# A windowed-attention and feed-forward kernel on eight cores: fp32 matmuls in place of three fp32r products of halves

## The chip, the cores and the metric

The kernel runs on the eight cores of one Trainium2 chip as one program; no core talks to another. Each core computes one half of one of the four sequences, with a halo in front of it. The metric is the device time in microseconds (us) of the slowest core, the median of several executions. The engines of a core are called as in the profile: PE (TensorE, matmuls; PEld its weight loads), DVE (VectorE), ACT (ScalarE), POOL (GpSimd) and SP (the queue that issues DMAs).

## The reference, cut to what matters

An attention without softmax with a group norm stands ahead of it (the prologue here), a layer norm at the end. Between them are six layers, each a windowed attention and a gated feed-forward:

```python
def attn_layer(x, Wqkv, qs, ksc, Wo):            # 16 heads of 64, D = 128, window 32
    q, k, v = heads(split(x @ Wqkv, 3))           # Wqkv: 128 x 3072
    q, k = l2norm(q) * qs, l2norm(k) * ksc        # then rotary embedding on q and k
    out = local_attention(q, k, v)                # softmax over the own and the last window
    return out.reshape(b, n, INNER) @ Wo
def ffn_layer(x, g, bln, W1, b1, W2, b2):
    a, gate = split(layernorm(x, g, bln) @ W1 + b1, 2)      # W1: 128 x 682
    return a * gelu(gate) @ W2 + b2
for i in range(DEPTH):                            # DEPTH = 6
    x = attn_layer(shift_tokens(x), ...) + x
    x = ffn_layer(shift_tokens(x), ...) + x
```

Everything is fp32. The products that the change touches are `x @ Wqkv` and `layernorm(x) @ W1`.

## The kernel before

**Tiling.** A core holds 640 tokens, five tiles of 128, as the columns of X (features on partitions). A unit is one quad of four heads on one tile: 6 layers x 5 tiles x 4 quads = 120 units. All engines run one loop over slots n, written out by hand and kept in step by semaphores; there is no scheduler. In slot n unit n is at its first stage and older units are at later ones (the lags: K_LAG 1, V_LAG and QT_LAG 2, S_LAG 3, MAX_LAG and EXP_LAG 4, PT_LAG and O_LAG 6, Y_LAG 7). A layer has 20 slots; below they are numbered 0 to 19 within a layer. The feed-forward of a layer goes in three chunks (tiles 0 and 1, 2 and 3, 4): its stages lie on five slots each, 15 to 19 of the layer, 3 to 7 and 7 to 11 of the next.

**One slot.** PE multiplies the tile's window with the q and k weights of the quad into the one bank QK_PS (512 columns), then transposes older probabilities (L1081), transposes q and k (L1094), makes scores (L1108), the v product of unit n-2 (256 columns), the output projection (L1129) and probabilities times v (L1143). ACT squares QK_PS (L871), copies transposed matrices to SBUF (L901, L910, L911), does the exponentials (L922) and copies v (L861). DVE adds masks and takes maxima (L626), sums the squares (L604), adds rotary parts (L668), and multiplies QK_PS by the rotary table (L690, L694), after which it signals rot_done. The next q,k product waits for rot_done, since it writes the same bank. POOL does the inverse square roots (L777), a rotary sum, and divides the probabilities.

**The products in halves.** A product of the layers is made of three fp32r matmuls: rounded window by rounded weights, rounded window by the weights' remainder, the window's remainder by rounded weights (`split_product`, L990; `up`, L1019). For this the halves are made beforehand. DVE casts Wqkv for the next layer in 12 pieces (`round_weights`, L419, in the slots of ROUND_SLOTS), POOL subtracts (`split_weights`, L727, in those of SPLIT_SLOTS). DVE casts and subtracts W1 (`round_w1`, `split_w1`, slots 2 and 6) and each tile's window (`window`, L503, in slots 2, 7, 10, 14 and 19, one step ahead of `sum_squares` and one behind the rotary sum). Of the normalized feed-forward input ACT writes fxn_hi and fxn (`scale_normal`, L839), and DVE subtracts (L681).

**Weights and queues.** SP issues all DMAs in the order of its code. Per unit it copies v into vs (`copy_values`, three DMAs, behind v_kept); at unit 17 of a layer it loads Wqkv of the layer after next (`load_quads`, L317), which waits for w_split. ACT's `keep_v` waits for the copies of a unit two before its own, as raw is a ring. Plain fp32 products stand in the kernel too: the prologue's (L951, L957, L970) and the second feed-forward product `down` (L1048), each of which the trace shows as two MATMUL instructions; a transpose is one, an fp32r product one.

Of the kernel before, what the change touches and what calls it, by code (L numbers as in the profile page):

```python
# [8 lines left out]
F32R = mybir.dt.float32r  # L9
ALU = mybir.AluOpType  # L10
# [73 lines left out]
def kernel_program(nc, x, wkv_t, bkv, wq_t, bq, gn_w, gn_b, wo_t, bo,  # L84
                   Wqkv, q_scale, k_scale, Wo, ln_g, ln_b, W1, b1, W2, b2,
                   rotary, band, ident_dram, block_in, seam_in, out):
    with ExitStack() as ctx:
# [6 lines left out]
        def sems(names):  # L94
# [58 lines left out]
        w1 = sb("w1", [P, 2 * HID])  # L153
        w1_hi = sb("w1_hi", [P, 2, 2 * HID], F32R)
        w1_lo = sb("w1_lo", [P, 2, 2 * HID], F32R)
# [4 lines left out]
        xw = sb("xw", [P, 2, 2, P], F32R)  # L160
# [24 lines left out]
        fxn_hi = sb("fxn_hi", [P, FT], F32R)  # L185
        fxn_lo = sb("fxn_lo", [P, FT], F32R)
# [12 lines left out]
        tables_set, w_high, w_split, xw_high, xw_ready, w1_high, w1_split = sems(  # L199
            "tables_set w_high w_split xw_high xw_ready w1_high w1_split")  # L200
# [15 lines left out]
        ft_done, fstat_done, faggr_done, eps_done, frs_done, fnorm_done, fback_done, fhigh_done, fsplit_done = sems(  # L216
            "ft_done fstat_done faggr_done eps_done frs_done fnorm_done fback_done fhigh_done fsplit_done")
# [13 lines left out]
        PIECES = QUADS * 3  # L231

        ROUND_SLOTS = (2, 2, 5, 6, 9, 9, 12, 13, 14, 14, 17, 17)
        SPLIT_SLOTS = (6, 6, 6, 6, 10, 10, 14, 15, 18, 18, 18, 18)

        W1_SLOTS = (2, 6)
# [3 lines left out]

        def pieces(n, slots):
            return [divmod(i, 3) for i, slot in enumerate(slots) if slot == n % UL]
# [52 lines left out]
        def _(sp):  # L295
# [39 lines left out]
            def load_feed_forward(l):  # L335
                wait(sp, w1_split, l)
                wait(sp, x_ready, (l - 1) * NCH)
                for dst, src in (
                    (w1[:], W1[l]),
# [48 lines left out]
        def _(dve):  # L388
# [30 lines left out]
            def round_weights(l, j, s):  # L419

                dve.wait_ge(wqkv_in[j], (l + 1) * 16)
                wait(dve, v_done, (l - 1) * UL)
# [812 lines left out]
```

## Time and profile before

| | us |
|---|---|
| median of three timed runs | 709.12 |
| lowest and highest | 705.62, 713.1 |
| span of the slowest core in the profiled execution | 704.0 |
| spans of the eight cores | 696.9 to 704.0 |
| busy on the slowest core: DVE, PE, ACT, POOL | 618.8, 587.1, 551.3, 532.4 |
| TensorE's mean granted clock, over the cores | 0.940 to 0.952 of 2.4 GHz |

The span runs from a core's first instruction to its last; a timed run has some more around it. The profiled execution has no other time of its own than this span. A busy time counts an instruction from start to end, so overlapping ones are counted once and a busy PE may still be waiting for weights. Times in rows are us from the span's start.

### The profile page before, as it was taken

The page shows a single profiled execution, that of the slowest core. Times are in us where ns is not written, and L with a number is a line of the kernel's source. Part 1 is how long each engine was busy: PE and PEld are TensorE (multiplying, and loading weights), DVE is VectorE, ACT ScalarE, POOL GpSimd, SP SyncE. Part 2 cuts the span into 40 slices and gives each one's busy share as a digit, 9 for nine tenths or more (in the row PEclk, how much of TensorE's full clock was granted, in tenths as well). Part 3 has the DMA queues.
Part 4 walks back from the last instruction along what each step waited for, and adds up shares of the span by engine and source line. Part 5 has one row for each costly group of instructions (what it writes and reads, how often), then busy time and mean ns, then how long its engine had stood idle before and what let it go on. Part 6 is the DMA issues. An engine that isn't in the chain of part 4 may idle for free. (4 is left out here: it accounts for less than half of the span.)

```text
span 704.0 us, 19522 instructions; the slowest of 8 cores (696.9 to 704.0 us)
## 1 busy us (share of the span) xinstructions
PE 587.1 (83%) x6588; PEld 476.6 (68%) x6588; DVE 618.8 (88%) x2538; ACT 551.3 (78%) x1761; POOL 532.4 (76%) x593
## 2 busy tenths in 40 slices
PE   6447888899888899888899888899898899889884
PEld 6235666777766777766777766777776778777763
DVE  4688899999999999999999899999999989899845
ACT  1226778889878888878988888888888889889881
POOL 1557899788879788879888789788879788779621
PEclk9757899999999999999999999999999999999996
DMA  6501121241211241211241211241211211111100
GB/s 179 160 27 44 51 64 45 67 125 46 55 45 38 67 136 47 60 38 42 65 136 47 49 49 41 67 135 47 57 47 41 69 38 46 32 39 47 35 25 19
DMA packets 65623, 43.42 MB, mean 62 GB/s; under 512 B 22262, under 2 KB 64628, under 8 KB 65524
## 3 DMA queue, kind: packets, MB, share of 16 engines
q1 hardware_dynamic: 65524, 42.18, 22.8%
q8 instruction: 53, 0.87, 0.5%
q14 instruction: 46, 0.38, 0.2%
HBM read 18.23 MB, written 0.33 MB: 26 GB/s over the span
## 5 line engine op out<-in xcount | busy, mean ns | idle before, releaser
L993 PE MATMUL bank<-wqkv_hi,xw 128*128 128x512 f32 x480 | 185.6, 398 | 82.0 <-DVE rot_memory L694 75.5
L922 ACT ACTIVATE probs<-scores,nbias,rnorm 128x96 f32<-128x96 f32 x480 | 218.3, 464 | 6.1 <-DVE nbias L646 5.6
L777 POOL TENSOR_TENSOR rnorm<-sumsq,half_neg 128x8 f32<-128x8 f32 x120 | 201.5, 1679 | 0.0
L993 PEld LDWEIGHTS bank<-wqkv_hi,xw 128*128 128x128 f32 x480 | 93.1, 194 | 120.6 <-issue 59.2
L755 POOL TENSOR_TENSOR probs<-probs,rsum 128x384 f32<-128x384 f32 x120 | 101.7, 847 | 94.9 <-DVE rsum L609 94.2
L871 ACT ACTIVATE square<-bank 128x512 f32<-128x512 f32 x120 | 71.7, 598 | 92.7 <-PE bank L993 91.9
L768 POOL TENSOR_TENSOR rot_memory<-rot_memory 128x256 f32<-128x256 f32 x120 | 91.1, 759 | 9.0 <-DVE rot_memory L694 8.9
L604 DVE TENSOR_REDUCE sumsq<-square 128x8 f32<-128x512 f32 x120 | 82.0, 683 | 16.3 <-ACT square L871 14.2
L922 ACT ACTIVATION_READ_ACCUMULATOR probs<-scores,nbias,rnorm 128x1 f32 x480 | 94.6, 197 | 0.0
L626 DVE CUSTOM_DVE_ANT_0 scores<-bank,masks 128x96 f32<-128x96 f32 x480 | 91.4, 245 | 1.8 <-PE bank L1108 1.8
L694 DVE TENSOR_TENSOR rot_memory<-bank,tables 128x256 f32<-128x256 f32 x240 | 89.2, 413 | 0.0
L993 PE MATMUL bank<-wqkv_lo,xw 128*128 128x512 f32 x240 | 84.0, 350 | 0.0
L690 DVE TENSOR_TENSOR rot_memory<-bank,tables 128x512 f32<-128x512 f32 x120 | 82.0, 684 | 0.9
L785 POOL TENSOR_TENSOR rot_memory<-rot_memory,rnorm 128x256 f32<-128x256 f32 x120 | 76.6, 638 | 8.2
L1143 PE MATMUL bank<-pT,vs_memory 96*64 96x64 f32 x1920 | 82.5, 228 | 0.0
L1094 PE MATMUL bank<-ident,rot_memory 128*128 128x128 f32 x480 | 76.8, 285 | 0.9 <-DVE oT L597 0.6
L1081 PE MATMUL bank<-ident,probs 128*96 128x128 f32 x480 | 75.4, 281 | 2.4 <-issue 1.4
L1143 PEld LDWEIGHTS bank<-pT,vs_memory 96*64 96x64 f32 x1920 | 65.9, 138 | 14.7 <-issue 0.4
L1129 PE MATMUL bank<-oT,wo 128*128 128x128 f32 x480 | 73.6, 276 | 0.9 <-ACT oT L866 0.9
L901 ACT ACTIVATE pT<-bank 96x512 f32<-96x512 f32 x120 | 70.3, 586 | 4.2 <-PE bank L1081 4.2
L1108 PE MATMUL bank<-k_sb,q_sb 64*64 64x96 f32 x1920 | 69.2, 261 | 3.6 <-DVE rowmax L626 3.1
L1081 PEld LDWEIGHTS bank<-ident,probs 128*96 128x96 f32 x480 | 56.3, 130 | 16.7 <-issue 7.6
(107 smaller groups left out, 1192.4 us busy)
## 6 DMA issues: line engine op xcount, KB each, us to landing
vs_memory<-raw_memory SPq DMA_DIRECT2D x120, 96.0 KB, 2.0
wqkv<-in_Wqkv SPq DMA_DIRECT2D x24, 384.0 KB, 6.7
vs_memory<-raw_memory SPq DMA_DIRECT2D x120, 64.0 KB, 2.0
wo<-in_Wo SPq DMA_DIRECT2D x6, 512.0 KB, 5.3
vs_memory<-raw_memory SPq DMA_DIRECT2D x96, 32.0 KB, 1.9
w<-in_W SPq DMA_DIRECT2D x6, 341.0 KB
w<-in_W SPq DMA_DIRECT2D x6, 128.0 KB
vs_memory<-k_sb SPq DMA_DIRECT2D x24, 32.0 KB, 2.0
```

The source lines that it names most:

```text
L604: dve.tensor_reduce(sumsq[:, r, 0, :], square[:], AX.X, ALU.add).then_inc(ssq_done, 1)
L626: last = dve.tensor_tensor_reduce(scores[:, r, h, :], S_PS[h % 2][:, (h // 2) * GK:(h // 2 + 1) * GK], masks[:, t, :], 1.0, -3e38, ALU.add ...
L690: dve.tensor_tensor(cos_sin[:, 0], heads, tab[:, :, 0, None, :].broadcast_to([P, 2, QH, DH]), ALU.mult)
L694: last = dve.tensor_tensor(cos_sin[:, 1, :, :, there], heads[:, :, :, here], tab[:, :, 1, None, here].broadcast_to([P, 2, QH, HALF]), ALU. ...
L755: pool.tensor_tensor(probs[:, r], probs[:, r], rsum[:, r, :, None].broadcast_to([P, QH, GK]), ALU.mult).then_inc(probs_done, 1)
L768: pool.tensor_tensor(k_cos, k_cos, k_sin, ALU.add).then_inc(ksum_done, 1)
L777: pool.tensor_tensor(rnorm[:, u % NORM_RING, :], sumsq[:, r, 1, :], half_neg[:, 0:2 * QH], ALU.pow).then_inc(rnorm_done, 1)
L922: last = act.activation(probs[:, u % PROB_RING, h, :], scores[:, u % SCORE_RING, h, :], ACT.Exp, bias=nbias[:, u % SCORE_RING, h:h + 1], s ...
L993: last = pe.matmul(dst, xw[:, g % 2, part, :], w[:, l % 2, j, columns].rearrange("p a n -> p (a n)"), start=(i == 0), stop=(i == 2))
L1081: last = pe.transpose(VP_PS[0:GK, h * P:h * P + P], probs[:, u % PROB_RING, h, :], ident[:])
L1094: last = pe.transpose(QO_PS[:, c * P:c * P + P], rot[:, u % ROT_RING, 0, 2 * c:2 * c + 2].rearrange("p h d -> p (h d)"), ident[:])
L1143: last = pe.matmul(QO_PS[64 * side:64 * side + 64, c * P + g * GQ:c * P + (g + 1) * GQ], vs[:, u % V_RING, g, h * DH:(h + 1) * DH], pT[:, ...
```

## The change

The q, k and v products and the first feed-forward product become one plain fp32 matmul each (`project`, and `part` in `up`). All casts and subtractions, their buffers and their semaphores go. X and fxn are read by PE as they are, so the waits for the layer's input (a_x, x_ready, x_seam) move from DVE's window step to PE. The freed SBUF holds Wqkv and W1 twice, by the parity of the layer; the loads wait for v_done, or for the loads before, in place of the split. ACT writes fxn alone.

```diff
-        wqkv = sb("wqkv", [P, QUADS, 3, QC])
-        wqkv_hi = sb("wqkv_hi", [P, 2, QUADS, 3, QC], F32R)
-        wqkv_lo = sb("wqkv_lo", [P, 2, QUADS, 3, QC], F32R)
+        wqkv = sb("wqkv", [P, 2, QUADS, 3, QC])
...
                 for j in range(QUADS):
 
-                    if l > 0:
-                        sp.wait_ge(w_split, (l - 1) * PIECES + (j + 1) * 3)
-                    sp.dma_start(wqkv[:, j], Wqkv[l].rearrange(
+                    if l > 1:
+                        sp.wait_ge(v_done, (l - 1) * UL - QUADS + j + 1)
+                    sp.dma_start(wqkv[:, l % 2, j], Wqkv[l].rearrange(
...
-                wait(sp, w1_split, l)
                 wait(sp, x_ready, (l - 1) * NCH)
+                wait(sp, ffn_in, l * NFFN * 16)
...
-            def split_product(dst, g, l, j, columns):
-
-                for i, (part, w) in enumerate(((0, wqkv_hi), (0, wqkv_lo), (1, wqkv_hi))):
-                    last = pe.matmul(dst, xw[:, g % 2, part, :],
-                                     w[:, l % 2, j, columns].rearrange("p a n -> p (a n)"),
-                                     start=(i == 0), stop=(i == 2))
-                return last
+            def project(dst, l, t, j, columns):
+
+                return pe.matmul(dst, X[:, WIN + t * P:WIN + (t + 1) * P],
+                                 wqkv[:, l % 2, j, columns].rearrange("p a n -> p (a n)"), start=True, stop=True)
...
                 def part(dst, c, cn):
-                    for i, (w, side) in enumerate(((w1_hi, fxn_hi), (w1_lo, fxn_hi), (w1_hi, fxn_lo))):
-                        last = pe.matmul(dst[0:cn], w[:, l % 2, c:c + cn], side[:, 0:n], start=(i == 0), stop=(i == 2))
-                    return last
+                    return pe.matmul(dst[0:cn], w1[:, l % 2, c:c + cn], fxn[:, 0:n], start=True, stop=True)
...
                     if j == 0:
-                        pe.wait_ge(xw_ready, u // QUADS + 1)
+                        if l == 0:
+                            pe.wait_ge(a_x, 1 if t == 0 else 2)
+                        else:
+                            pe.wait_ge(x_ready, (l - 1) * NCH + chunk_of_tile(t) + 1)
+                        pe.wait_ge(x_seam, l + 1)
                     if t == 0:
-                        pe.wait_ge(w_split, l * PIECES + (j + 1) * 3)
+                        pe.wait_ge(wqkv_in[j], (l + 1) * 16)
```

On DVE, in slot 7 of a middle layer, before the change (X<-bank is the residual of a feed-forward chunk, xw the window's halves, rot_memory holds the rotary products):

```order
L604 TENSOR_REDUCE sumsq<-square 128x8
L562 SCALAR_TENSOR_TENSOR X<-bank,fcols,Y 64x256 x2
L609 RECIPROCAL rsum<-rowsum 128x4
L646 SCALAR_TENSOR_TENSOR nbias<-rowmax,rnorm 128x4
L515 CAST xw<-X 128x128
L668 TENSOR_TENSOR rot_memory<-rot_memory 128x256
L518 TENSOR_TENSOR xw<-X,xw 128x128
L676 TENSOR_SCALAR sumsq<-sumsq 128x8
L690 TENSOR_TENSOR rot_memory<-bank,tables 128x512
L694 TENSOR_TENSOR rot_memory<-bank,tables 128x8x32 x2
```

and the same place of the same layer after it:

```order
L545 TENSOR_REDUCE sumsq<-square 128x8
L503 SCALAR_TENSOR_TENSOR X<-bank,fcols,Y 64x256 x2
L550 RECIPROCAL rsum<-rowsum 128x4
L587 SCALAR_TENSOR_TENSOR nbias<-rowmax,rnorm 128x4
L605 TENSOR_TENSOR rot_memory<-rot_memory 128x256
L611 TENSOR_SCALAR sumsq<-sumsq 128x8
L619 TENSOR_TENSOR rot_memory<-bank,tables 128x512
L623 TENSOR_TENSOR rot_memory<-bank,tables 128x8x32 x2
```

The window's cast and subtraction are gone from between the residual and the rotary products that free QK_PS; the other instructions stand in their old order.

On ACT, from slot 17 into slot 18 of a middle layer, before (square<-bank is the square of QK_PS, fxn the normalized feed-forward input, gate the gelu):

```order
L871 ACTIVATE square<-bank 128x512
L844 ACTIVATE fxn_hi<-bank,fcols 128x256
L901 ACTIVATE pT<-bank 96x512
L844 ACTIVATE fxn<-bank,fcols 128x256
L910 ACTIVATE q_sb<-bank 128x256
L911 ACTIVATE k_sb<-bank 128x2x128
L922 ACTIVATE probs,rowsum<-scores,nbias,rnorm 128x96 x4
L861 ACTIVATE raw_memory<-bank 128x256
L853 ACT_TABLE_LOAD
L853 ACTIVATE gate<-bank,fcols 128x256 x2
L871 ACTIVATE square<-bank 128x512
```

and after:

```order
L773 ACTIVATE square<-bank 128x512
L801 ACTIVATE pT<-bank 96x512
L748 ACTIVATE fxn<-bank,fcols 128x256
L808 ACTIVATE q_sb<-bank 128x256
L809 ACTIVATE k_sb<-bank 128x2x128
L820 ACTIVATE probs,rowsum<-scores,nbias,rnorm 128x96 x4
L763 ACTIVATE raw_memory<-bank 128x256
L755 ACT_TABLE_LOAD
L755 ACTIVATE gate<-bank,fcols 128x256 x2
L773 ACTIVATE square<-bank 128x512
```

The first of two activations of the feed-forward input is gone, and pT stands directly behind the square.

## Rows read from the trace of the kernel before

**Rows 1.** The page's head: span of the slowest core and of the eight.
```profile
span 704.0 us, 19522 instructions; the slowest of 8 cores (696.9 to 704.0 us)
```

**Rows 2.** Stretch: length; busy us (count) of PE, PEld, DVE, ACT, POOL; clock; DMA.
```profile
457.40:562.00 104.60, 91.76 (x1082) 75.55 (x1082) 98.90 (x408) 90.16 (x290) 87.10 (x96) 0.98 0.25 65
```

**Rows 3.** Timeline, slot 0: start us, us, engine, line, instruction, [idle before].
```profile
352.37 0.47 PE L993 MATMUL bank<-wqkv_hi,xw 128*128 128x512 f32 x1 [2.15 <-DVE rot_memory L694]
...
352.68 0.39 PE L993 MATMUL bank<-wqkv_lo,xw 128*128 128x512 f32 x1
...
352.91 0.40 PE L993 MATMUL bank<-wqkv_hi,xw 128*128 128x512 f32 x1
...
353.34 0.60 ACT L871 ACTIVATE square<-bank 128x512 f32<-128x512 f32 x1 [2.20 <-PE bank L993]
...
353.97 0.69 DVE L604 TENSOR_REDUCE sumsq<-square 128x8 f32<-128x512 f32 x1 [0.41 <-ACT square L871]
...
355.58 0.74 DVE L694 TENSOR_TENSOR rot_memory<-bank,tables 128x256 f32<-128x256 f32 x2
...
356.47 0.47 PE L993 MATMUL bank<-wqkv_hi,xw 128*128 128x512 f32 x1 [0.19 <-DVE rot_memory L694]
```

**Rows 4.** Timeline of PE, plain fp32 products of the prologue.
```profile
14.84 1.02 PE L957 MATMUL bank<-raw_memory,wq_sb 128*128 128x512 f32 x2
15.70 0.38 PE L963 MATMUL bank<-rot_memory 128*128 128x128 f32 x2
...
20.38 1.12 PE L970 MATMUL bank<-vs_memory,state 128*128 128x512 f32 x2 [1.87 <-DVE state L455]
```

**Rows 5.** Timeline of PE, slot 17 into 18; second feed-forward product (slot 19).
```profile
333.90 0.50 PE L993 MATMUL bank<-wqkv_hi,xw 128*128 128x512 f32 x1 [0.40 <-DVE rot_memory L694]
...
336.48 0.38 PE L993 MATMUL bank<-wqkv_hi,xw 128*128 128x256 f32 x1
...
336.93 0.61 PE L1129 MATMUL bank<-oT,wo 128*128 128x128 f32 x4
...
338.09 0.39 PE L1025 MATMUL bank<-fxn_hi,w_hi 128*128 128x256 f32 x1
...
338.91 0.39 PE L993 MATMUL bank<-wqkv_hi,xw 128*128 128x512 f32 x1
...
345.79 1.46 PE L1048 MATMUL bank<-hidden,w 128*128 128x256 f32 x6
```

**Rows 6.** DVE by line, part of the removed work: xcount, busy us, mean ns.
```profile
L423 DVE CAST wqkv_hi<-wqkv 128x256 fp32r<-128x256 f32 x72 | 29.1, 437 | 3.1 <-DMA wqkv<-in_Wqkv 3.1
...
L433 DVE TENSOR_TENSOR w_lo<-w,w_hi 128x682 fp32r<-128x682 f32 x6 | 5.5, 919 | 0.0
L681 DVE TENSOR_TENSOR fxn_lo<-fxn,fxn_hi 128x256 fp32r<-128x256 f32 x12 | 5.1, 425 | 4.2 <-ACT fxn L844 4.2
```

**Rows 7.** Timeline of ACT, slot 17 into 18.
```profile
335.39 0.56 ACT L844 ACTIVATE fxn_hi<-bank,fcols 128x256 fp32r<-128x256 f32 x1
335.83 0.59 ACT L901 ACTIVATE pT<-bank 96x512 f32<-96x512 f32 x1
...
341.52 0.60 ACT L871 ACTIVATE square<-bank 128x512 f32<-128x512 f32 x1
```

**Rows 8.** Slots, cut at ends of the rotary products; columns of rows 2.
```profile
533.40:539.19 5.79, 4.37 (x52) 3.39 (x52) 5.71 (x24) 4.50 (x16) 5.36 (x7) 1.00 0.14 37
637.87:642.30 4.43, 4.31 (x52) 3.40 (x52) 4.12 (x19) 4.12 (x17) 4.04 (x5) 1.00 0.17 44
554.67:561.97 7.30, 5.25 (x56) 4.34 (x56) 7.13 (x26) 5.84 (x22) 5.16 (x7) 1.00 0.21 38
657.59:663.94 6.35, 5.31 (x57) 4.44 (x58) 6.20 (x23) 5.79 (x22) 3.90 (x4) 1.00 0.13 32
138.90:143.69 4.79, 4.64 (x34) 3.75 (x34) 3.66 (x17) 2.48 (x7) 3.73 (x4) 0.65 0.61 157
```

**Rows 9.** DMA issues of the page: xcount, KB each, median us to landing.
```profile
vs_memory<-raw_memory SPq DMA_DIRECT2D x120, 96.0 KB, 2.0
```

More of the change, by code:

```diff
@@ L449, in _ @@
                                   bkv_sb[:, None, :].broadcast_to([P, 2, 2 * D]), ALU.add).then_inc(a_kv, 1)
-            for s in range(3):
-                round_weights(0, 0, s)
             dve.wait_ge(consts_in, NCONST * 16)
@@ L455, in _ @@
             dve.tensor_tensor(state[:], bank[6][:, 0:P], block[:, 0, :], ALU.mult).then_inc(a_state, 1)
-            for j in range(1, QUADS):
-                for s in range(3):
-                    round_weights(0, j, s)
             dve.wait_ge(a_mean_ps, 1)
@@ L652, in _ @@
                         invert_sums(n)
-                next_window = n < UNITS - QUADS and j_now == (
-                    WINDOW_SLOTS[(n // QUADS + 1) % TILES] if n >= QUADS else QUADS - 1)
                 if (f := chunk(n, 3)) is not None:
@@ L659, in _ @@
                     gated(f, 1)
-                if next_window:
-                    window(n // QUADS + 1, 0)
                 if not squares_first(n):
@@ L676, in _ @@
                     dve.tensor_scalar(sumsq[:, r, 1, :], sumsq[:, r, 0, :], 1e-24, None, ALU.max).then_inc(floor_done, 1)
-                if (f := chunk(n, 2)) is not None:
-                    w = chunk_columns(f)[1] * P
-                    dve.wait_ge(fhigh_done, f + 1)
-                    dve.tensor_tensor(fxn_lo[:, 0:w], fxn[:, 0:w], fxn_hi[:, 0:w],
-                                      ALU.subtract).then_inc(fsplit_done, 1)
                 if (u := unit(n, 0)) is not None:
@@ L843, in scale_normal @@
                 act.wait_ge(fback_done, f + 1)
-                done = act.activation(dst[:, 0:w], f_ps(f)[1][:, 0:w], ACT.Identity, scale=fcols[:, l % 2, 0:1],
-                                      bias=fcols[:, l % 2, 1:2])
-                if dst is fxn:
-                    done.then_inc(fhigh_done, 1)
+                act.activation(fxn[:, 0:w], f_ps(f)[1][:, 0:w], ACT.Identity, scale=fcols[:, l % 2, 0:1],
+                               bias=fcols[:, l % 2, 1:2]).then_inc(fscaled_done, 1)
             def gelu(f, k):
@@ L896, in _ @@
                     take_squares(n)
-                if n < UNITS and (f := chunk(n, 2)) is not None:
-                    scale_normal(f, fxn_hi)
                 if (u := unit(n, PT_LAG)) is not None:
@@ L902, in _ @@
                 if (f := chunk(n, 2)) is not None:
-                    if n >= UNITS:
-                        scale_normal(f, fxn_hi)
-                    scale_normal(f, fxn)
+                    scale_normal(f)
                 if (u := unit(n, QT_LAG)) is not None:
@@ L1119, in _ @@
                         wait(pe, v_kept, u)
[L1120 removed]
+                    project(VP_PS[:, 0:QC], l, t, j, slice(2, 3)).then_inc(v_done, 1)
                 if (u := unit(n, Y_LAG)) is not None:
```

90 lines of the change are left out of this document (12 added, 78 removed).

## Prediction

> **What bounds the kernel now.** I read the page's span first, then the busy time of each engine over one whole layer, then one ordinary slot instruction by instruction, and last the slots that are longer than that. The slowest core spans 704.0 us [rows 1]; the three timed runs lie at 705.62 to 713.1 us, median 709.12, so about 5 us lie around the span. I make the sum against the span and carry those 5 us over unchanged; this kernel's runs spread by about 1%, so 1% is what a measurement can tell from no change.
>
> In a steady layer of 104.6 us VectorE (DVE) is busy 98.9 us, TensorE (PE) 91.8, ScalarE (ACT) 90.2, GpSimd (POOL) 87.1 [rows 2]. No single engine is full; a layer is 20 slots (one per unit, numbered 0 to 19 here), and different things end different slots.
>
> An ordinary slot (0 of a layer) takes 4.10 us from one q,k product to the next, 352.37 to 356.47 [rows 3]. It is a ring: the three passes into QK_PS run from 352.37 to 353.31, ACT's square ends at 353.94, DVE reduces it from 353.97, and its last rotary product reads QK_PS until 356.32; only then may PE overwrite the bank. DVE sat idle 0.41 us before the reduction, waiting for ACT's square. So here the product itself is on the path, and anything that lengthens it lengthens the slot.
>
> Other slots are led by DVE's own work. Slot 15 takes 5.79 us in a middle layer, with DVE busy 5.71, and 4.43 us in the last layer, where nothing is rounded for a next layer (and no rotary table is made) [rows 8]. Slot 19 takes 7.30 us in a middle layer and 6.35 in the last, which has no next window to round and subtract [rows 8]. These pairs show, on the chip, what the slots are worth without part of the work that the change removes.
>
> A third kind (5 with 6, 9 with 10, 17 with 18) is led by ACT: the square of the second slot, at 341.52, comes behind the two gelu and their table load, although the q,k product, begun at 338.91 [rows 5], was over within the next 0.96 us.
>
> **The change part by part.** *The q,k product.* Before: three passes of 512 columns, the second and third 0.23 us apart; from first start to last end 0.94 us [rows 3]. After: one plain fp32 matmul, which the trace of the prologue shows as two instructions. Two of them take 1.12 us from start to end when PE had been waiting [rows 4]; back to back, two occupy 15.70 - 14.84 = 0.86 us, 0.43 a pass. On the ring that is 1.12 against 0.94 to 0.96 (first start to 353.31, or up to that from one slot to another): I take +0.17 us a slot. As PE time it is 0.86 and a weight load of 0.1 against three times 0.23 and the same load: +0.17 again.
>
> The Trainium skill ("TensorE: Matmul & The Clock Gate", section "Back-to-back issue gap") gives columns / 2.4 + 2.5 ns at full clock, an estimate of 0.216 us for 512 columns. The three rounded passes agree with it roughly (0.23); the plain pass took 0.43, so here the measurement decides, and the result by the rule is among the rivals.
>
> *The v product.* Before 336.48 to 336.93, 0.45 us [rows 5]. A plain pass of 256 columns takes (1.46 - 0.38)/5 = 0.216 us from the second feed-forward product, whose six passes stand in one row; for the last I take 0.38, the length that a 256-column pass has in the same rows [rows 5]. Two of them and about 0.1 us of weight load are 0.53: +0.08 on PE, not on the ring.
>
> *The feed-forward product.* Six passes of 256 columns, two products, take 0.82 us from 338.09 to 338.91 [rows 5]; four plain ones take 0.86, or 0.96 with the load: +0.09, six times a layer. The third chunk has 128 columns; it loses a third of its passes, and I set that against the others: 0 for all. PE's time a layer grows by 20 x 0.25, 5 us, from 91.8 to about 97: it will be the fullest engine.
>
> *DVE.* The casts of the layer weights cost 72 x 0.437 us [rows 6], 4 to 5 us a layer; the window's cast and subtraction, the W1 cast and subtraction (0.92 us each for the latter [rows 6]) and the fxn subtraction (0.43 [rows 6]) make it about 11 us of busy time a layer. Only what stands in a DVE-led slot counts. Slot by slot, for a steady layer: slot 15: -1.1 (the pair gives 1.36, of which about 0.3 is a rotary table that stays). Slots 3, 13, 14, 16: -0.85 (W1 cast and two weight casts, down to the ring), -0.2, -0.25, -0.15. Slot 19: -0.85 (the pair gives 0.95, less the seam column that the last layer lacks). Slot 7 carries the W1 subtraction and a window: -1.7. Slot 11 carries a table and no window: 0. Sum -5.1.
>
> *ACT.* One activation of 0.56 us goes, fxn_hi at 335.39, which held up pT at 335.83 by 0.44 [rows 7]. pT must also wait for PE, now 0.17 later, so each ACT-led pair gains 0.27: -0.8 for three. In two of the pairs DVE's tail shortens too, by the casts and GpSimd's weight subtractions that fall on them: -0.5 and -0.7. Sum -2.0. In the first slot of each pair the fxn subtraction, which waited for ACT, goes as well; but PE then arrives late at the second slot and ACT decides it, so I count no more.
>
> *What gets worse.* Five ring slots (0, 1, 4, 8, 12) pay 0.17: +0.85; slot 2 loses a window's subtraction and stays. In slots 19, 7 and 11 PE will be late: from slot 17 to the end of 18 it gathers 2 x 0.25 for q,k and v and 0.3 for the first product, 0.8 us, while the ACT pair ends 0.27 earlier; part of it goes into the wait for the bank in which PE used to stand. Between 0 and 0.8 each; I take 0.2, near the low end, since DVE leads these slots: +0.6.
>
> *GpSimd and the queues.* GpSimd, 87.1 us of the layer, loses all its weight subtractions; they are on no path except by the pairs above: 0 more. On SP the loads of Wqkv now wait for v_done instead of w_split; the last quad waits for the v product of slot 21, and the copies of v for units 18 and 19 stand behind it. They go out up to one slot later, and need 2.0 us to land [rows 9]; ACT's keep_v of two slots later waits for the first of them. Between 0 and 0.5 us, four times; I take 0.
>
> A steady layer: -5.1 - 2.0 + 0.85 + 0.6 = -5.65 us, four times: -23. The first layer has no feed-forward slots before 17 but the same rounding, and some five slots at the lower clock, where a fourth stream of 512 columns at 1.2 GHz costs 0.43 each: -4. The last layer has nothing rounded for a successor; W1 (slots 3 and 7), a window and fxn go, the ring slots pay: -0.5. The prologue loses the first window's two instructions and pays one longer product at the lower clock, under half a us each: 0. The last feed-forward chunk, on which nothing else lies, loses fxn_hi and fxn_lo (0.56 and 0.43 at 256 columns [rows 6, 7], less at its 128) and a third of its 18 passes: -2. Sum -31.5, rounded to -30, as the slots' gains are read from pairs that differ in more than one thing.
>
> *The clock.* In the steady layer the mean granted clock is 0.98 [rows 2], so some 4 of 104.6 us lie at the lower level (1.2 GHz). Falls come behind slots 11 and 19, in which PE stands still for 7.30 - 5.25 = 2.05 us [rows 8]; the slot after one took 4.79 instead of 4.10 us [rows 8], at 0.65 of the clock. That wait shrinks to about 1 us. With about one fall a layer at 0.7 us for the slot and up to as much again for the next, all gone would give -8, none 0, and each that stays costs some 0.3 more; I take -2.
>
> Sum: -32 us, span 672, time 709.1 - 32 = 677 us. Bounds: PE's new load of about 97 us a layer allows at most -7.8 a layer, some -45 in all (664); if PE's thinner margin (below) costs 0.2 us in each of 12 short slots a layer, -18 is left (691).
>
> **The rivals.**
> 1. *PE becomes the engine that all wait for.* In a dense slot it needs 338.09 - 333.90 = 4.19 us from the q,k product to the first feed-forward product [rows 5], some 0.2 of it two transposes that an ordinary slot lacks; with +0.25 that is 4.22, against a ring of 4.27. Any wait inside the slot now shows. For it: the margin of 0.05. Against it: probs, pT and k are ready as much later as PE asks later. At 0.2 us a short slot: 691.
> 2. *More is gained*: no fall of the clock is left and the DVE-led slots come down to the ring: 667.
> 3. *Slower: the clock stays low.* PE's products have more columns to stream, so they lose more at the lower level: q,k +0.86 and v +0.43, 1.3 us a slot over the ring of 4.27. If PE ran half of the 120 slots so, that is 78 us against a gain of 32: 755. It decides from some 25 slots on (30 for 1% slower). Against it: 1.00 stands in every slot row but the one after a fall [rows 8], and PE will stand still less. The Trainium skill (the same page, section "Seeing it yourself") says that a sustained dense load on several cores can hold a die at 13/16 of the clock; an estimate by that is 97/0.81 = 119 us a layer, about 780 in all. No run here shows that level.
> 4. *Plain passes at the rate of rounded ones*: 0.43 less on the ring than in rows 4, in five slots of six layers, 13 us: 664. The prologue's passes are of the same shape at clock 1.00, so it has almost no chance. It is also what the gap of the Trainium skill, named above, comes to.
>
> **How the numbers follow.** Forecast (about 669 to 687) 0.68; PE-bound 0.15, and 0.04 of that beyond -1%, where waits of 0.4 us a slot eat the gain; more gained 0.12; slower by the clock 0.04; rival 4 0.01. Faster by over 1%: 0.68 + 0.11 + 0.12 + 0.01 = 0.92; same 0.04; slower 0.04. The range holds the forecast, both PE bounds and the larger gain: 662 to 693.
>
> **What would show it.** Right: the plain q,k product is two passes 0.43 us apart; an ordinary slot reads 4.27; slot 15 about 4.6, slot 19 about 6.7, a steady layer about 99 us; PE busiest, at about 97% of a layer; DVE near 87 us. Wrong: ordinary slots at 4.5 or more with PE waiting inside them for probs, pT or vs; a granted clock well below 0.95; or ACT waiting at keep_v for a copy in slot 2 of a layer.

## The result, and the profile after

The changed kernel takes 669.7 us (median of four runs, 669.35 to 678.42); the kernel before, run beside it, takes 709.69 (705.62 to 713.1). The ratio is 0.9472, with a 95% interval of 0.9403 to 0.9541. The prediction was 677, its range 662 to 693.

The head of the page and the granted clock of the 40 slices, for the changed kernel:

```profile
span 668.0 us, 18479 instructions; the slowest of 8 cores (664.3 to 668.0 us)
PE 605.3 (91%) x6240; PEld 445.7 (67%) x6240; DVE 561.9 (84%) x2376; ACT 542.2 (81%) x1743; POOL 475.2 (71%) x521
...
PEclk8857999999999999999999999999999999999996
```

The slowest core's span went from 704.0 [rows 1] to 668.0 us. In place of DVE, PE is now the busiest engine, and from the fifth slice to the last but one every slice shows a clock of 0.9 or more.

A steady layer and single slots after the change, core 2. The columns are length; busy us (count) of PE, PEld, DVE, ACT, POOL; clock; DMA. The rows are layer 3 (counting from 0), slots 3, 13, 15 and 19 of that layer, and slots 0 and 7 of the next:

```profile
331.86:431.15 99.29, 94.60 (x1024) 70.58 (x1024) 89.94 (x381) 88.75 (x287) 77.97 (x84) 1.00 0.26 69
344.65:349.30 4.65, 4.54 (x52) 3.24 (x50) 4.11 (x19) 4.33 (x17) 3.99 (x5) 1.00 0.19 45
396.18:400.38 4.20, 4.18 (x50) 3.04 (x48) 3.99 (x20) 3.68 (x14) 3.33 (x5) 1.00 0.18 47
404.74:409.47 4.73, 4.55 (x50) 3.24 (x50) 4.65 (x20) 4.32 (x17) 4.45 (x6) 1.00 0.16 42
424.72:431.15 6.43, 5.56 (x60) 4.19 (x56) 6.28 (x24) 6.29 (x22) 3.97 (x4) 1.00 0.23 39
431.15:435.41 4.26, 4.12 (x48) 3.04 (x48) 3.65 (x17) 2.98 (x11) 3.69 (x4) 1.00 0.41 118
464.11:470.41 6.30, 5.89 (x61) 4.33 (x57) 5.88 (x21) 6.29 (x23) 3.89 (x4) 1.00 0.13 33
```

Against [rows 2] the layer is 5.3 us shorter, PE does 2.8 us more in it and DVE 9.0 less, and the clock is 1.00 instead of 0.98. Slot 15 went from 5.79 to 4.73 and slot 19 from 7.30 to 6.43 [rows 8]. In slot 13 PE is busy for 4.18 of 4.20 us; what ends that slot is looked at below. In slot 19 PE now stands still for 0.87 us, where it stood for 2.05 [rows 8].

The ring of an ordinary slot (0), in the timeline after, with the v product that follows:

```profile
431.29 1.10 PE L890 MATMUL bank<-wqkv,X 128*128 128x512 f32 x2 [1.01 <-DVE rot_memory L623]
...
432.43 0.60 ACT L773 ACTIVATE square<-bank 128x512 f32<-128x512 f32 x1 [1.40 <-PE bank L890]
...
433.06 0.69 DVE L545 TENSOR_REDUCE sumsq<-square 128x8 f32<-128x512 f32 x1 [0.57 <-ACT square L773]
...
433.68 0.70 PE L890 MATMUL bank<-wqkv,X 128*128 128x256 f32 x2
...
434.22 0.61 PE L1026 MATMUL bank<-oT,wo 128*128 128x128 f32 x4
...
434.67 0.74 DVE L623 TENSOR_TENSOR rot_memory<-bank,tables 128x256 f32<-128x256 f32 x2
...
435.55 0.67 PE L890 MATMUL bank<-wqkv,X 128*128 128x512 f32 x1
```

The q,k product takes 1.10 us from start to end (0.94 before, [rows 3]), DVE waits 0.57 us for the square instead of 0.41, and from one product to the next there are 4.26 us instead of 4.10. The v product holds PE for 434.22 - 433.68 = 0.54 us.

Slot 13, in which PE hardly stands still, ends on the same ring:

```profile
399.64 0.74 DVE L623 TENSOR_TENSOR rot_memory<-bank,tables 128x256 f32<-128x256 f32 x2
399.73 0.69 PE L1040 MATMUL bank<-pT,vs_memory 96*64 96x64 f32 x16
400.44 0.70 PE L890 MATMUL bank<-wqkv,X 128*128 128x512 f32 x1
```

The last rotary product frees the bank at 399.64 + 0.74 = 400.38, and the next q,k product starts 0.06 us behind it; in slot 0, where PE had been waiting, it starts 0.14 behind (434.67 + 0.74 = 435.41, then 435.55). That is why slots 5, 9, 13 and 17 take 4.20 and not 4.26. PE's own work fills them almost; experiment 8 measures by how much it does not.

**Where the time came from.** Cutting every core's trace at the ends of the rotary products gives the length of each layer and slot, and the clock records give the falls (to 0.5 of the clock, the level of 1.2 GHz; each is counted in the layer in which it starts). Over the eight cores the kernel before had 6.62 falls a core in layers 1 to 5, 53 in all; the changed one has 0.38, three in all. What a fall costs shows in one core of the kernel before, in layers with none, with one, and with two of which the second lasts twice as long (core 5, layers 1, 2 and 4, columns as above):

```profile
135.31:239.27 103.96, 90.14 (x1082) 74.25 (x1082) 98.15 (x408) 89.90 (x290) 87.57 (x96) 1.00 0.25 66
239.27:345.01 105.74, 91.68 (x1082) 75.41 (x1082) 98.44 (x409) 90.21 (x290) 87.10 (x96) 0.98 0.24 65
450.71:558.37 107.66, 94.22 (x1082) 77.47 (x1082) 98.23 (x409) 90.55 (x290) 86.92 (x96) 0.95 0.24 63
```

In the first of them slot 18 took 5.91 us where 35 of the 40 layers 1 to 5 of that kernel's cores have 6.32, so I take 103.96 + 0.41 = 104.37 for its layer without a fall. With that the mean over the eight cores splits so:

| | predicted, us | measured, us |
|---|---|---|
| four steady layers without falls | -22.6 | 4 x (99.24 - 104.37) = -20.5 |
| falls, layers 1 to 5 | -2 | -6.6 |
| first layer | -4 | 99.75 to 95.81: -3.9 |
| last layer | -0.5 | 99.35 to 98.57: -0.8 |
| ahead of the first layer | 0 | 37.2 to 35.3: -1.9 |
| behind the last rotary product | -2 | 40.1 to 38.5: -1.6 |
| all | -32 | -35.3 |

(The prediction prints -31.5 for a sum of four terms that is -29.5, goes on with -30, and comes to -32 with the clock's -2; its terms as they stand here add up to -31.1.) The median of the runs fell by 40, some 4 more than the slowest core's span; the runs spread by 1%, and I do not split that rest. In a few executions the cores of one die run longer at a lower mean clock (in one of the kernel before four cores took 714.1 to 715.6 us at 0.81 to 0.82, the other four 699.3 to 704.0 at 0.94 to 0.95); medians and ranges below include them, ratios do not.

### The profile page after: what moved, and what is told of

It reads as the page before. It is cut to its first block, busy times and chain, and to the rows that moved or that the text cites. A ratio compares the mean times of both kernels' runs of the same rounds, so it can differ in the third digit from the quotient of the medians.

```text
span 668.0 us, 18479 instructions; the slowest of 8 cores (664.3 to 668.0 us)
## 1 busy us (share of the span) xinstructions
PE 605.3 (91%) x6240; PEld 445.7 (67%) x6240; DVE 561.9 (84%) x2376; ACT 542.2 (81%) x1743; POOL 475.2 (71%) x521
## 4 chain that ended last, share of the span: by engine, by line
PE 43%; DVE 32%; ACT 15%; issue 5%; DMA 3%; SPq 1%; POOL 1%; POOLq 0%; ACTq 0%
PE bank L890 18%; DVE rot_memory L623 5%; DVE sumsq L545 5%; ACT probs L820 5%; DVE rot_memory L619 5%; PE bank L1040 4%; PE bank L978 4%; PE bank L1005 4%; PE bank L991 3%; PE bank L1026 3%; PE bank L919 3%; DVE rot_memory L605 3%; ACT square L773 3%; DVE sumsq L611 3%; DVE scores L567 2%
## 5 line engine op out<-in xcount | busy, mean ns | idle before, releaser
L890 PE MATMUL bank<-wqkv,X 128*128 128x512 f32 x480 | 220.5, 542 | 35.7 <-DVE rot_memory L623 28.5
L684 POOL TENSOR_TENSOR rnorm<-sumsq,half_neg 128x8 f32<-128x8 f32 x120 | 199.3, 1661 | 0.0
L890 PEld LDWEIGHTS bank<-wqkv,X 128*128 128x128 f32 x480 | 74.9, 192 | 69.2 <-issue 34.2
L675 POOL TENSOR_TENSOR rot_memory<-rot_memory 128x256 f32<-128x256 f32 x120 | 89.2, 743 | 28.1 <-DVE rot_memory L623 28.1
L692 POOL TENSOR_TENSOR rot_memory<-rot_memory,rnorm 128x256 f32<-128x256 f32 x120 | 74.2, 618 | 8.2
L1026 PEld LDWEIGHTS bank<-oT,wo 128*128 128x128 f32 x480 | 72.1, 191 | 7.5 <-ACT oT L768 1.4
L978 PE MATMUL bank<-ident,probs 128*96 128x128 f32 x480 | 72.6, 274 | 2.4 <-issue 1.3
L991 PE MATMUL bank<-ident,rot_memory 128*128 128x128 f32 x480 | 73.8, 277 | 0.0
```

What stands on the lines that cost most here:

```text
L684: pool.tensor_tensor(rnorm[:, u % NORM_RING, :], sumsq[:, r, 1, :], half_neg[:, 0:2 * QH], ALU.pow).then_inc(rnorm_done, 1)
L890: return pe.matmul(dst, X[:, WIN + t * P:WIN + (t + 1) * P], wqkv[:, l % 2, j, columns].rearrange("p a n -> p (a n)"), start=True, stop=True)
L978: last = pe.transpose(VP_PS[0:GK, h * P:h * P + P], probs[:, u % PROB_RING, h, :], ident[:])
L1026: last = pe.matmul(Y_PS[:, 0:P], wo[:, l % 2, 2 * j + c, :], oT[:, u % O_RING, c * P:c * P + P], start=(j == 0 and c == 0), stop=(j == QUA ...
```

## The experiments

All times stand against runs of the kernel before on the same chip (medians 707.3 to 709.7). "Layer" is a layer without a fall of the clock, "falls" the mean number a core has in layers 1 to 5.

| kernel | median, us (lowest to highest) | ratio, 95% interval | layer, us | falls |
|---|---|---|---|---|
| before | 709.69 (705.62 to 713.1) | 1 | 104.37 | 6.62 |
| changed | 669.7 (669.35 to 678.42) | 0.9472 [0.9403, 0.9541] | 99.24 | 0.38 |
| casts_back | 673.35 (672.76 to 678.23) | 0.9531 [0.9492, 0.9569] | 100.0 | 0.25 |
| casts_pool_back | 677.25 (675.08 to 683.7) | 0.9575 [0.9514, 0.9635] | 100.14 | 0.25 |
| ff_halves_back | 678.0 (677.96 to 680.27) | 0.9592 [0.9563, 0.9621] | 100.7 | 0 |
| window_back | 689.59 (684.04 to 697.87) | 0.9719 [0.9643, 0.9794] | 101.5 | 2.5 |
| all_back | 718.09 (715.34 to 722.15) | 1.0152 [1.0109, 1.0196] | 105.58 | 5.75 |
| ff_plain_only | 692.54 (691.09 to 695.29) | 0.9774 [0.9746, 0.9802] | 101.81 | 4.75 |
| qkv_rounded | 662.19 (655.99 to 684.86) | 0.9321 [0.9232, 0.941] | 97.02 | 1.0 |
| v_twice | 693.09 (691.58 to 711.51) | 0.9776 [0.9738, 0.9814] | 103.6 | 0 |
| before_pe_filled | 704.58 (702.43 to 729.16) | 0.9966 [0.9935, 0.9997] | 105.2 | 0.62 |

**1. DVE's casts of the layer weights, back in the changed kernel.** Nothing reads what they write.

```diff
+            def round_weights(l, j, s):
+
+                dve.wait_ge(wqkv_in[j], (l + 1) * 16)
+                dve.tensor_copy(wqkv_hi[:, j, s], wqkv[:, l % 2, j, s])
...
+                if n < UNITS - UL:
+                    for i, slot in enumerate(ROUND_SLOTS):
+                        if slot == n % UL:
+                            round_weights(l_now + 1, *divmod(i, 3))
```

> The changed kernel with VectorE's 12 casts of Wqkv a layer put back into their old slots, into a buffer that nothing reads. Theory A (the gain is work lifted from slots that VectorE leads): slots 3, 13, 14 and 15 of a layer grow by 0.4 to 0.9, 0.2, 0.4 and 0.4 to 0.9 us, the others stay, as ScalarE or the ring hides the rest; 1.6 to 2.4 us a layer, five layers, span 668 + 8 to 12 = 676 to 680. Rival B (most of the gain is the clock that no longer falls): under 3 us, unless falls of the granted clock come back. Rival C (a cast costs what it did only because GpSimd's subtractions stood beside it): slots grow by half of A, 4 to 6 us in all.

They cost 0.76 us a layer; the medians differ by 3.7 us, though the two ratios' intervals overlap. Theory A, which saw slots 3, 13 and 14 grow too and 8 to 12 us, missed; rival C, with 4 to 6 us, is nearest in size, and experiment 6 tests its reason. The casts take 12 x 0.40 = 4.8 us of each layer:

```profile
L409 DVE CAST wqkv_hi<-wqkv 128x256 fp32r<-128x256 f32 x60 | 22.5, 402 | 0.0
```

Only slot 15 (4.74 to 5.25) and slot 7 (6.30 to 6.59) become longer; the other casts go into DVE's waits for the square or into slots that ACT sets. Busy time that is removed is not time gained.

**2. The window's cast and subtraction, back.**

```diff
+                    dve.tensor_copy(xw[:, side, 0], columns).then_inc(xw_high, 1)
+                else:
+                    dve.wait_ge(xw_high, g)
+                    dve.tensor_tensor(xw[:, side, 1], columns, xw[:, side, 0], ALU.subtract)
...
+                if next_window:
+                    window(n // QUADS + 1, 0)
                 if not squares_first(n):
...
+                if next_window:
+                    window(n // QUADS + 1, 1)
```

> The changed kernel with the window's cast and subtraction put back on VectorE, read by nothing. A: slots 19 and 7 grow by about 0.9 us each, slots 2, 10 and 14 by 0.2 to 0.4; 2.4 us a layer, span 668 + 14 = 682. In slot 19 TensorE again waits about 1.9 us for the bank. If such a wait is what lets the clock fall, some of the falls behind slots 11 and 19 come back, up to 7 us more. B: no more than 3 us without falls.

This is the dearest single part, some 15 us: the median is 20 us above the changed kernel's, but in the traced execution four cores stood at a clock of 0.81 for a while (see the rivals below), and another one shows mean clocks as low. The other two took 684.0 and 684.9, and the four undisturbed cores of the trace average 681.0 us against the changed kernel's 666.0. It costs in two ways. A layer without a fall grows by 2.26 us, 9 in four: slot 19 by 0.88, slot 7 by 0.74, slot 14 by 0.32, slots 2 and 10 by 0.2 each. And falls come back behind slot 19: 2.5 a core, some 4 us. Both are as theory A had them. Slot 19 of layer 3 and slots 0 and 1 of layer 4 in this kernel, core 2:

```profile
442.68:449.98 7.30, 5.55 (x60) 4.18 (x55) 7.12 (x26) 6.30 (x22) 3.73 (x4) 1.00 0.24 40
449.98:454.98 5.00, 4.85 (x31) 3.20 (x32) 3.66 (x18) 2.47 (x7) 3.72 (x4) 0.66 0.63 160
454.98:459.98 5.00, 5.00 (x67) 3.70 (x66) 3.75 (x17) 4.43 (x18) 3.36 (x4) 1.00 0.37 117
```

PE does the same 5.55 us of work in slot 19 as in the changed kernel, but stands still for 1.75 instead of 0.87; the clock of the next slot is 0.66, and the two slots behind take 10.0 us in place of 8.5.

**3. The halves of the feed-forward product, back.** W1's cast and subtraction, fxn_hi on ACT ahead of pT, and the subtraction on DVE, for which PE waits as it did before.

```diff
+                if n < UNITS and (f := chunk(n, 2)) is not None:
+                    scale_high(f)
                 if (u := unit(n, PT_LAG)) is not None:
...
-                        pe.wait_ge(fscaled_done, f + 1)
+                        pe.wait_ge(fsplit_done, f + 1)
```

> The changed kernel with the feed-forward's halves put back (cast and subtraction of W1, fxn_hi on ScalarE, fxn_lo on VectorE, the first product waiting for it), which the plain product does not read. A: slot 3 +0.55, slot 7 +0.6, each of the three ScalarE-led pairs +0.3, the last chunk +1.4: 2.0 us a layer and the end, 668 + 13 = 681. B: under 3 us without falls.

They cost 8.3 us, 1.46 a layer (theory A: 13 and 2.0). Each ACT-led pair grows by 0.29 (5 with 6: 10.96 to 11.25; 9 with 10: 10.53 to 10.82; 17 with 18: 10.96 to 11.25), and slot 7 by 0.51, where W1's subtraction stands; slot 3, for which 0.55 had been expected, grows by 0.08. The stretch behind the last rotary product goes from 38.4 to 40.2 us, about what it was before the change (40.1). No fall comes back.

**4. All of it back, with GpSimd's subtractions too.** The three edits above in one kernel, and the twelve subtractions of experiment 6; the products stay plain.

> The changed kernel with all of VectorE's, ScalarE's and GpSimd's old work on halves put back, read by nothing; only the products stay plain. A: the single costs add up, 10 + 14 + 13, and GpSimd's subtractions some 5 more, 668 + 42 = 710, above the kernel before by the price of the plain products (0.17 us in each ring slot, about 6 us). If the single costs overlap in the slots (slot 3 and 7 carry several), 700. B: about 668 plus the falls that come back, 676.

This is what the plain products do with all of the old work kept: 1.5% slower than before by the runs, and 708.3 us instead of 701.4 in the mean of the spans, near the 6 us that had been expected of them (the time itself had been put at 710). Slots 7, 15 and 19 are what they were (7.77, 5.78, 7.30), the falls are back at 5.75 a core, and a layer without a fall takes 1.2 us more than before:

```profile
137.03:242.62 105.59, 95.03 (x1024) 70.59 (x1024) 98.05 (x409) 90.26 (x290) 87.04 (x96) 1.00 0.25 65
```

The parts don't add up: alone they are 0.9, 1.46 and 2.26 a layer (casts with subtractions, feed-forward, window), 4.6 in all, and together 6.3. Most of the excess lies in slots 15, 10 and 3. Slot 15 takes 4.73 in the changed kernel, 5.03 with the casts and subtractions, 4.69 with the window, 4.73 with the feed-forward's halves, and 5.78 with all. I read it so that a part alone goes partly into time in which the engines wait anyway, and that the others find this time used up; no run separates that further.

**5. PE kept at work in the kernel before.** Eight products of the identity by itself, which nobody reads, in the slots in which PE stood still.

```diff
+                if n < UNITS and n % UL in (7, 11, 19) and (u := unit(n, Y_LAG)) is not None:
+                    wait(pe, y_written, u // QUADS)
+                    for _ in range(8):
+                        pe.matmul(Y_PS[:, 2 * P:3 * P], ident[:], ident[:], start=True, stop=True)
```

> The kernel before the change, with eight products of the identity by itself added on TensorE, into columns of a bank that nobody reads, in slots 7, 11 and 19 of each layer, where TensorE stands still for about 2 us. Theory: the falls of the granted clock follow that standstill and each costs time in the slots behind it; with TensorE busy there most falls go, and the time is 700 to 705 us, 5 to 9 below the kernel before. Rival: the falls have another cause, or cost nothing on the path; then the time is 708 to 713 and the falls stand where they stood.

Some 5.5 us more of PE work in each layer make the kernel no slower, and the falls are nearly gone: 0.62 a core instead of 6.62. None of the 40 behind slots 7, 11 and 19 is left; the five that stay begin right behind slot 10, to which nothing was added (13 did before). Slot 19 of layer 2 and the slot behind it, and slot 12, core 2:

```profile
340.98:348.29 7.31, 7.03 (x72) 6.13 (x72) 7.14 (x26) 5.83 (x22) 5.15 (x7) 1.00 0.18 30
348.29:352.39 4.10, 3.91 (x50) 3.20 (x50) 3.66 (x18) 2.99 (x11) 3.53 (x4) 1.00 0.49 134
306.01:310.63 4.62, 4.56 (x67) 3.74 (x66) 3.77 (x18) 3.00 (x11) 3.21 (x4) 1.00 0.18 46
```

Slot 19 keeps its length, since DVE leads it, but PE is now busy for 7.03 of it, and slot 0 takes 4.10 at clock 1.00 where it took 4.79 at 0.65 behind a fall [rows 8]. So it is PE's standstill that brings the falls. In slot 12 the added work itself is late (4.62 instead of 4.10); with slot 13 that costs 0.8 us a layer, some 4 in all, and leaves of the falls' 7 us a gain of 2.7 in the medians. The time lies within the theory's 700 to 705, at its upper end for that reason, and the interval ends just below 1: that the falls go is clear, that time is gained hardly.

**6. The casts with GpSimd's subtractions.**

```diff
+                            pool.wait_ge(w_high, (n // UL) * 12 + i + 1)
+                            pool.tensor_tensor(wqkv_lo[:, j, s], wqkv[:, (n // UL + 1) % 2, j, s], wqkv_hi[:, j, s],
+                                               ALU.subtract).then_inc(w_split, 1)
```

> The changed kernel with DVE's twelve casts of the layer weights and also GpSimd's twelve subtractions put back, each in its old slot; nothing reads what they write, so the output is that of the changed kernel. With the casts alone the time was 673.35 us, 3.7 above the changed kernel. Theory: the subtractions make DVE's casts and the instructions beside them longer and hold up GpSimd's own work, so that the casts cost little only without them; then slots 13, 15 and 16 lengthen again and the time is 678 to 684. Rival: GpSimd has room, the subtractions lie beside other work, and the time is that of the casts alone, 672 to 676.

The time, 677.25, falls between the two. In a steady layer the rival holds: 100.14 against 100.0, though GpSimd does 87.3 us of work in it instead of 78.7. What is left of the 3.9 us over the casts alone lies in the first layer (98.03 instead of 95.57, mean of the cores) and ahead of it (35.9 instead of 34.7). A cast takes 0.415 to 0.422 us beside the subtractions, by core, and 0.399 to 0.403 without: they do not disturb each other much.

**7. q, k and v in three rounded passes, without any cast.**

```diff
-                return pe.matmul(dst, X[:, WIN + t * P:WIN + (t + 1) * P],
-                                 wqkv[:, l % 2, j, columns].rearrange("p a n -> p (a n)"), start=True, stop=True)
+                for i in range(3):
+                    last = pe.matmul(dst, xw[:], wqkv_hi[:, j, columns].rearrange("p a n -> p (a n)"),
+                                     start=(i == 0), stop=(i == 2))
+                return last
```

> The changed kernel with q, k and v as three fp32r passes again, of operands that are rounded once in the prologue (a 128 x 128 piece and a 128 x 256 piece of the first weights), so that no cast and no subtraction comes back. It leaves out that q, k and v depend on the layer's input and weights. Theory: the plain product costs 0.17 us in the ring slots and 0.25 of TensorE's time in each slot; without it ring slots read 4.10 again, a layer loses 1 to 2 us, and the time is 658 to 664. Rival: what ends most slots is DVE and ACT, and the longer product lies beside their work; then the time is 668 to 671.

The theory holds: 662, a layer of 97.02 instead of 99.24, and ring slots of 4.10 (core 2: layer 1, and slot 1 of layer 4):

```profile
127.58:224.60 97.02, 89.98 (x1064) 73.66 (x1064) 89.22 (x382) 88.72 (x287) 78.59 (x84) 1.00 0.27 70
423.44:427.54 4.10, 3.91 (x50) 3.19 (x50) 3.84 (x17) 3.67 (x14) 3.50 (x5) 1.00 0.71 230
```

The longer plain passes cost 2.2 us a layer: 0.16 in each of slots 0, 1, 2, 4, 8 and 12 (1.0 together), and 1.2 in slots 5, 7, 9, 13, 14, 16 and 17 (0.09 to 0.30 each). In slots 3, 10, 11, 15 and 19 they cost nothing. Some falls return (1.0 a core).

**8. The v product twice.**

```diff
+                    project(VP_PS[:, 0:QC], l, t, j, slice(2, 3))
```

> The changed kernel with each v product made twice, one behind the other into the same bank: 0.43 to 0.53 us more for TensorE in each slot, off the ring of the q,k product. Theory: TensorE's margin in the slots with little feed-forward work is 0.1 us or less, so nearly all of it shows: ordinary slots at 4.6 to 4.75, a layer 6 to 8 us longer, the time 706 to 718. Rival: TensorE has some 5 us a layer free and waits for the bank in slots 0, 8, 11 and 12, where it takes up most of the lag; then ordinary slots stay under 4.4, a layer grows by 1 to 3 us and the time is 676 to 688.

Neither: 693, and a layer of 103.6. A layer and the ordinary slot 1, core 2:

```profile
340.43:444.04 103.61, 101.91 (x1064) 78.12 (x1064) 88.81 (x382) 88.95 (x287) 77.94 (x84) 1.00 0.25 66
448.31:452.85 4.54, 4.54 (x57) 3.42 (x55) 3.75 (x17) 3.67 (x14) 3.39 (x5) 1.00 0.74 213
```

Of 0.43 us added, 0.28 show in an ordinary slot, so its margin is 0.15; in slots 5, 9, 13 and 17 0.34 show (4.20 to 4.54), a margin of 0.09. So PE alone set none of them in the changed kernel: by this its own work in such a slot is about 4.54 - 0.43 = 4.11 us. The long ACT-led slots 6, 10 and 18 take it without growing, but hand it on: slots 7 and 19 grow by 0.87 and 0.80. Slots 0, 8, 11 and 12, in which PE waited for the bank, take all of it. Half of the work added on PE comes out as time (4.4 of 20 x 0.43 = 8.6 us a layer), and no fall is left on any core.

**9. The kernel before with only the feed-forward product plain.**

```diff
-                    for i, (w, side) in enumerate(((w1_hi, fxn_hi), (w1_lo, fxn_hi), (w1_hi, fxn_lo))):
-                        last = pe.matmul(dst[0:cn], w[:, l % 2, c:c + cn], side[:, 0:n], start=(i == 0), stop=(i == 2))
-                    return last
+                    return pe.matmul(dst[0:cn], w1[:, l % 2, c:c + cn], fxn[:, 0:n], start=True, stop=True)
```

> The kernel before the change with only the feed-forward product made plain: W1's cast and subtraction, fxn_hi and fxn_lo go, while q, k and v keep their halves, casts and GpSimd's subtractions. From the other side, putting the halves' work of this product back into the changed kernel took 1.46 us a layer that is free of falls of the clock. Theory (the parts add up): a layer free of falls comes out near 102.5 us where the kernel before has 103.96, the window's work still holds TensorE up in slots 7, 11 and 19, so the falls stay, and the time is 695 to 702. Rival (the parts overlap: with the casts and the window still there, DVE leads the slots and the freed work only opens idle time): under 0.7 us a layer, time 702 to 707.

692.54, lower than both. Half of the layer's gain is had by this edit alone, 104.37 to 101.81:

```profile
344.75:446.56 101.81, 89.98 (x1064) 73.62 (x1064) 96.37 (x404) 88.94 (x287) 87.49 (x96) 1.00 0.26 67
```

That is 2.6 us a layer where putting the halves back into the changed kernel (experiment 3) took 1.46. So the parts don't add from this side either. The pairs 5 with 6 and 17 with 18 give 0.27 here and 0.29 there. The difference lies in slots 3 (0.43 here, 0.08 there) and 7 (0.77, 0.51) and in the pair 9 with 10 (0.82, 0.29), where casts and the window's work still stand. Slots 5, 17 and 9 fall to 4.09, 4.09 and 4.04, as in experiment 7; in the changed kernel the longer q,k product makes them 4.20. The falls stay, 4.75 a core, as the window's work does.

## Why the prediction was right, and where its terms missed

**The time** lay in the range and on the side that had 0.92. The sum of -32 stands against -35.3 in the mean of the spans and -36.0 in the slowest core's.

**The ring** was as worked out from the prologue's rows: 1.10 us for the product (1.12 predicted), 0.54 for v (0.53), an ordinary slot of 4.26 (4.27), +0.8 us a layer in slots 0, 1, 4, 8 and 12 (0.85). Experiment 7 shows that the length of the plain pass is its cause. The Trainium skill ("FP8 and Floating Point Precision", section "TensorE Precision Notes") says that true fp32 takes four passes through the array. The rows roughly agree: two instructions of 0.43 us, 0.86 together, where a rounded pass of the same 512 columns takes 0.23 [rows 3, 4].

**The DVE-led slots** 15 and 19 came out at -1.04 and -0.87 (predicted -1.1, and -0.85 with 0.2 of PE's lateness against it), slot 7 at -1.46 (-1.7 + 0.2), slot 11 at 0. Their pairs with the last layer were good guides. In slots 3, 13, 14 and 16 the step "down to the ring" overstated the gain: -0.85 together instead of -1.45. Slot 3 stops at 4.65, as two additions of the residual (Y, 0.57 us on DVE) stay in it, which I had not looked up; 13 and 14 stop at 4.20 and 4.35, the first of them at the ring.

**The ACT-led pairs** gave -0.66, -0.87 and -0.12 (predicted -0.77, -0.97 and -0.27): the mechanism stands, but with fxn_hi back, and fxn's subtraction with it, a pair grows by 0.29 (experiment 3) and not by the 0.44 that was read from the timeline; less the 0.16 by which the plain product is longer, that leaves the 0.12 of the last pair. The pair 17, 18 after the change, ACT and PE:

```profile
414.97 0.60 ACT L773 ACTIVATE square<-bank 128x512 f32<-128x512 f32 x1 [0.28 <-PE bank L890]
415.63 0.59 ACT L801 ACTIVATE pT<-bank 96x512 f32<-96x512 f32 x1
...
418.14 1.13 PE L919 MATMUL bank<-fxn,w 128*128 128x256 f32 x4
...
419.11 1.02 PE L890 MATMUL bank<-wqkv,X 128*128 128x512 f32 x2
419.30 1.28 ACT L755 ACT_TABLE_LOAD   x1
...
421.32 0.60 ACT L773 ACTIVATE square<-bank 128x512 f32<-128x512 f32 x1
```

The square of slot 18 starts 6.35 us behind that of slot 17, and 1.19 us after the end of its product (419.11 + 1.02): ACT decides, as predicted, although PE comes 1.15 us after the rotary product.

All in all a steady layer gained 5.1 us without falls, where 5.65 were predicted. It came to 99.3 us (about 99 predicted) with PE busy for 95% of it (97% predicted) and DVE for 89.9 us (87). The instructions that left DVE add up to 11.3 us a layer, as reckoned, but the busy time counts overlapping ones once and fell by 8.2 (98.15 to 89.94); and the 91.8 us from which PE's load was reckoned held falls (90.1 in a layer without, and +4.5 rather than +5).

**The clock** is the term that was mis-sized: "about one fall a layer", "all gone would give -8, none 0", "I take -2". The price was about right (1.1 us a fall over layers 1 to 5, 1.3 to 1.5 where one stands alone), and there were 6.62 a core; but nearly all went, and with them 6.6 us. The prediction had read the place in its rows, PE standing still in slots 11 and 19 (of the 53 falls 23 begin at the end of slot 19 or right behind it and 6 behind slot 11; 13 come so with slot 10 and 11 with slot 7, which it does not name there). It had reckoned that the standstill would shrink to 1 us (0.87 in slot 19); it then took a quarter of the -8, and nearly all of it came. Experiment 5 shows from the kernel before that the standstill is the cause, experiment 2 from the one after. The two misses, falls by 4.6 and steady layers by 2.1 the other way, partly offset each other, so that the sum came nearer than its terms by luck.

One thing I had overlooked: the standstill in slot 11 is 1.38 us, hardly less than the 1.61 before. Slots 10 and 11 of layer 3 in the changed kernel, then slots 10 to 12 of the same layer in all_back (core 2 of each):

```profile
379.29:385.62 6.33, 5.81 (x66) 4.44 (x60) 4.87 (x21) 6.28 (x15) 4.16 (x5) 1.00 0.43 117
385.62:391.92 6.30, 4.92 (x54) 3.77 (x54) 6.15 (x25) 5.74 (x22) 4.41 (x5) 1.00 0.12 33
399.50:406.49 6.99, 5.55 (x60) 4.25 (x59) 6.06 (x25) 6.90 (x17) 5.27 (x6) 1.00 0.42 114
406.49:412.79 6.30, 4.92 (x54) 3.77 (x54) 6.14 (x24) 5.04 (x19) 4.41 (x5) 1.00 0.07 16
412.79:417.50 4.71, 4.57 (x28) 2.98 (x29) 3.18 (x15) 2.07 (x5) 3.75 (x4) 0.64 0.18 45
```

PE stands still for 1.38 us in slot 11 of both, yet 3 falls begin behind that slot in the changed kernel and 10 in all_back, on eight cores and in five layers each. What differs is the slot ahead, with 0.52 us of standstill in the one and 1.44 in the other. So a slot's own standstill does not decide alone; how the two count together was not tested.

**The rivals.** PE-bound (691) did not come, but it is close: PE's margin is 0.09 us in slots 5, 9, 13 and 17 and 0.15 in an ordinary one, and experiment 8, which adds 0.43 a slot, lands at 693. The prediction put PE's need in a short slot at 4.22 (its terms give 4.24), a margin of 0.05; the 4.11 of experiment 8 leave more. "More gained" (667) was right in its first half, no falls, and not in its second, slots down to the ring. For the lower clock, the prediction's remark that no run shows a level of 0.81 does not hold: the trace of the kernel before has it on cores 6 and 7 for 4.5 and 2.6 us in the prologue, and two experiments had it for longer. The changed kernel's trace does not show it. This is core 2 of window_back:

```profile
80.00:100.00 20.00, 20.00 (x195) 14.29 (x194) 17.40 (x81) 15.10 (x52) 15.63 (x18) 0.81 0.26 71
```

Cores 2 to 5 stood there for 111 to 119 us, with PE busy throughout; layers 0 and 1 of core 2 took 103.8 and 106.3 us, against 96.9 (mean of the other four cores) and 101.5 (a layer without a fall): 12 us, a tenth. In before_pe_filled cores 0 and 1 stood there for 105 and 112 us, and layers 0 and 1 of core 0 took 103.1 and 107.4 against 101.0 and 105.2 on core 2: 4 us. So the kernel with plain products lost more at this level than the one with rounded ones, as the rival has it, though the two differ in more than that; its condition did not occur in the changed kernel's trace. (In one of the changed kernel's four executions, 678.42 us, cores 0 and 1 had a mean clock of 0.935 and took 676.5 us, the others 664.2 to 666.6; of that one there is no trace.) By its estimate of 1.3 us a slot the 22 or so slots would have lost 29 us; that price was for 1.2 GHz, and too high for this level. By the rule named in the prediction (the Trainium skill, "TensorE: Matmul & The Clock Gate", section "Seeing it yourself"), a dense load on several cores takes a whole die to 13/16 of the clock and holds it there while the load lasts. The level of 0.81 agrees. The traces differ in the rest: in window_back cores 0 and 1 stood at 1.00 while 2 and 3 of the same die stood at 0.81, and on no core did it last. The execution of the kernel before that is named with the result, with four cores of one die at a mean of 0.81 to 0.82, is nearer to it.

**What stays open:** why 1.9 us went ahead of the first layer, where starts differ by some 4 us between cores and runs; and why slot 18 of the kernel before takes 5.91 us in a few layers and 6.32 in the others.

## What to carry to other kernels

Splitting a product into cheaper rounded passes saves little on TensorE (0.16 us of 1.10 here) and puts casts and subtractions on engines that may lead other slots; with all of that work kept, the plain product cost 1.5%, and without it it saved 5.3%. Count such work by slot and in company: a part alone may hide, and a second in the same slot does not. And look for places where TensorE stands still behind another engine and the next slot's granted clock is low: there the slots behind pay again, and work taken off the other engine can pay a second time.

## What the runs showed of the hardware that was not expected

Eight unread products in each of three slots a layer, 5.5 us of PE work, took nearly all falls away and made the kernel before no slower (2.7 us faster by the medians, the interval ending just below 1). A fall of the clock cost the plain products 1.5 us, spread over two slots of 5.00 us in place of 4.27. And in two traces the level of 0.81 held part of a die's cores for 105 to 119 us, from some 60 us after the start on, then left for the rest of the execution, with the same dense work going on.
